# Layer 1's absent-edge mask moves to VectorE with a new order; layer 4 becomes one straight program

**Profile.** The page is one execution under the profiler, slowest core; times in us unless marked ns, Lnnn a source line. Parts: engine busy times, 40 slices in busy tenths (PEclk is TensorE's granted clock), DMA queues, the critical chain, the costliest instruction groups (busy, mean ns, idle before and its releaser), DMA issues. The chain is left out here.

```text
span 3477.6 us, 68687 instructions
## 1 busy us (share of the span) xinstructions
PE 3016.2 (87%) x25224; PEld 2593.4 (75%) x25224; DVE 2430.6 (70%) x5405; ACT 1930.0 (55%) x4008; POOL 540.7 (16%) x433
## 2 busy tenths in 40 slices
PE   4899999999998967999999969999597788779777
PEld 4688877888887856888888857888586667658666
DVE  3888888888888745999999964555446455555655
ACT  3777777777776736999999953333322222222122
POOL 2222232222222210000000001111100110110011
PEclk9999999999999988999999989999798899889888
DMA  4334343333343204555555521221301101110110
GB/s 123 81 80 104 106 108 81 80 80 96 104 110 88 62 30 124 130 128 132 131 132 135 129 72 58 67 68 64 113 31 48 48 6 42 48 48 0 48 48 12
DMA packets 198036, 277.89 MB, mean 80 GB/s; under 512 B 23056, under 2 KB 105616, under 8 KB 197776
## 3 DMA queue, kind: packets, MB, share of 16 engines
q1 hardware_dynamic: 197776, 274.44, 29.2%
HBM read 98.20 MB, written 41.94 MB: 40 GB/s over the span
## 5 line engine op out<-in xcount | busy, mean ns | idle before, releaser
L822 DVE CUSTOM_DVE_ANT_0 l_prob<-l_score_bank,l_bias 128x512 f32<-128x512 f32 x1024 | 692.4, 685 | 125.3 <-PE l_score_bank L629 90.9
L719 ACT ACTIVATE l_prob<-l_prob,l_low 128x512 f32<-128x512 f32 x1024 | 732.3, 719 | 61.2 <-DVE l_low L822 57.4
L636 PE MATMUL l_turn_bank<-l_ident,l_prob 128*128 128x128 f32 x4096 | 613.0, 275 | 9.8 <-DVE l_probT L830 4.3
L636 PEld LDWEIGHTS l_turn_bank<-l_ident,l_prob 128*128 128x128 f32 x4096 | 487.9, 141 | 108.3 <-issue 36.4
L725 ACT ACTIVATE l_probT<-l_turn_bank 128x512 f32<-128x512 f32 x640 | 378.7, 594 | 170.1 <-PE l_turn_bank L636 141.3
L629 PE MATMUL l_score_bank<-l_stack 128*128 128x512 f32 x1024 | 450.7, 465 | 18.1 <-DMA l_stack<-l_parts 13.6
L830 DVE COPY l_probT<-l_turn_bank 128x512 f32<-128x512 f32 x384 | 263.6, 686 | 42.8 <-PE l_turn_bank L636 42.5
L649 PE MATMUL l_mix_bank<-l_probT,l_value 128*32 128x128 f32 x8192 | 281.1, 283 | 0.2 <-ACT l_value L790 0.2
L649 PEld LDWEIGHTS l_mix_bank<-l_probT,l_value 128*32 128x32 f32 x8192 | 217.5, 113 | 49.8 <-issue 45.2
L629 PEld LDWEIGHTS l_score_bank<-l_stack 128*128 128x128 f32 x1024 | 188.4, 193 | 56.6 <-issue 28.0
L213 PE MATMUL l_bank<-l_wdh,l_feats 128*128 128x512 f32 x256 | 108.5, 424 | 137.6 <-PEq L202 137.6
(11 more groups left out here) (287 smaller groups left out, 7497.5 us busy)
## 6 DMA issues: line engine op xcount, KB each, us to landing
l_stack<-l_parts SPq DMA_DIRECT2D x1024, 128.0 KB, 2.4
l_adj<-adj SPq DMA_DIRECT2D x34, 1024.0 KB, 7.0
l_x_sb<-x SPq DMA_DIRECT2D x50, 512.0 KB, 3.9
l_bias<-no_edge SPq DMA_DIRECT2D x34, 512.0 KB, 4.7
x<-l_xres SPq DMA_DIRECT2D x32, 512.0 KB, 3.1
l_hid_in<-x_t SPq DMA_DIRECT2D x18, 512.0 KB, 7.7
no_edge<-l_edge SPq DMA_DIRECT2D x16, 512.0 KB, 8.1
x_t<-l_hid_t SPq DMA_DIRECT2D x16, 512.0 KB, 3.1
```

Of the source, the lines that this page charges most:

```text
L636: mm = pe.transpose(turn_bank[:, n % 2, b * P:(b + 1) * P], prob[:, n % 4, b * P:(b + 1) * P], ident[:])
L719: act.activation(prob[:, n % 4], prob[:, n % 4], ACT.Exp, bias=low[s][:, column(i):column(i) + 1], scale=-1.0, accum_out=total[s][:, colum ...
L822: dve.tensor_tensor_reduce(prob[:, n % 4], score_bank[:, n % SCORES], bias[s][:, q], -HEAD_SCALE, 3e38, ALU.add, ALU.min, low[s][:, column ...
```

**Old kernel.**

| what | before |
|---|---|
| time, median of 3 runs | 3482.2 us |
| profiled execution, its own time / span | 3479.2 us / 3477.6 us |
| granted TensorE clock, mean of the span | 0.936 |
| TensorE busy | 3016.2 us (87%) |
| VectorE busy | 2430.6 us (70%) |
| ScalarE busy | 1930.0 us (55%) |
| GpSimd busy | 540.7 us (16%) |
| VectorE's pass over the adjacency for the bias (line 890), median of 16 | 1.218 us |

**Task.**

```python
# layer 1: pre-norm attention, then an MLP
bias = where(adj > 0, 0.1 * edge * adj, -inf)          # edge is adj here
attn = softmax(q @ k.T / sqrt(HD) + bias)
x1 = x + (attn @ v) @ wo + bo
x = x1 + gelu(ln2(x1) @ w1 + b1) @ w2 + b2
# layers 2 and 3: softmax(where(adj == 0, -inf, scores)) @ v, projection, residual, layer norm
# layer 4
mask = adj[None] == labels[:, None, None, None]         # 4 labels
weight = mask / (sum(mask, -1) + EPS)
agg = einsum('dbmn,bnh->bmdh', weight, hid).reshape(B, N, 4 * H)
out = relu(agg @ Wd.T + bd)
r = sigmoid(out @ Wri.T + bri + hid @ Wrh.T + brh)
z = sigmoid(out @ Wzi.T + bzi + hid @ Wzh.T + bzh)
n = tanh(out @ Wni.T + bni + r * (hid @ Wnh.T + bnh))
y = layer_norm((1 - z) * n + z * hid)
```

**Change tried.** In layer 1 the mask of absent edges is written by VectorE in place of GpSimd, and the orders of all five engines are new; VectorE has the step after the first partial sum of the second MLP half. In layer 3 the loop carries a hint for its back edge. In layer 4 the loop, its barriers and the preparing block are gone: as in layer 1, a pattern per graph is repeated over 16 graphs in one block, each step with a lag, and waits count up over the graphs. The matmuls, activations and vector operations of a graph are the same.

```diff
 ORDERS_0 = { ...
     "dve":
+        ... floa.0+2 row.22+2 row.23+2 sum.0+2 noedge.0+2 floa.1+2 row.24+2 ...
     "pool":
-        hi.6+1 hi.7+1 res.0+1 rstd2.0 noedge.0 hi.0 hi.1 addb2.0 rstd1.0 hi.2 hi.3 hi.4 hi.5
+        res.0+1 rstd2.0 addb2.0 hi.0 hi.1 rstd1.0 hi.2 hi.3 hi.4 hi.5 hi.6 hi.7
...
-                    elif k == "noedge":
-                        adj_loaded.wait(pool, g, 16)
-                        no_edge_stored.wait(pool, g - 1, 16)
-                        pool.tensor_scalar(edge_b[:], adj_sb[:], 0.0, MASKED, ALU.is_equal, ALU.mult)\
-                            .then_inc(no_edge_made.of(g), 1)
+                    elif k == "noedge":
+                        adj_loaded.wait(dve, g, 16)
+                        no_edge_stored.wait(dve, g - 1, 16)
+                        dve.tensor_scalar(edge_b[:], adj_sb[:], 0.0, MASKED, ALU.is_equal, ALU.mult)\
+                            .then_inc(no_edge_made.of(g), 1)
...
-        with nc.Fori(0, graphs // STREAMS) as pair:
+        with nc.Fori(0, graphs // STREAMS, hint_back_edge=True) as pair:
             emit(placed(ORDER_2), pair * STREAMS, (pair * STREAMS + STREAMS) % graphs)
             ph.clear()
...
-ORDER_3 = """ load.0 hold.0 load.1 map0.0 hold.1 map0.1 label0.0 mean0.0 ... norm.1 mask0.0 store.1 mask0.1 """
+ORDERS_3 = {
+    "pe": """
+        label.10+4 label.11+4 adjt.0+3 adjt.1+3 label.12+4 label.13+4 label.14+4 label.15+4 map.0+3 map.1+3
+        turn.0+4 turn.1+4 map.2+3 map.3+3 gate.0+4 gate.1+4 label.0+3 label.1+3 gate.2+4 gate.3+4 label.2+3
+        label.3+3 gate.4+4 label.4+3 label.5+3 label.6+3 label.7+3 gate.5+4 gate.6+4 gate.7+4 map.4+3 map.5+3
+        map.6+3 map.7+3 turnn.0+4 turnn.1+4 label.8+3 label.9+3
+    """,
+    ...
+    "pool": """
+        keep.0+4 keep.1+4 hold.0+2 rstd.0+4
+    """,
+    "sp": """
+        store.0+4 loadadj.0+1 loadhid.0+1
+    """,
+}
...
+        def work(engine):
+            latest = max(late for _, _, late in orders[engine])
+            for k in range(graphs + latest):
+                for kind, i, late in orders[engine]:
+                    if 0 <= k - late < graphs:
+                        yield kind, i, k - late
...
-        emit(merged(prepare, 1), None, 0)
         ph.clear()
-        with nc.Fori(0, graphs // STREAMS) as pair:
-            emit(placed(ORDER_3), pair * STREAMS, (pair * STREAMS + STREAMS) % graphs)
-            ph.clear()
```

More of the change, by code:

```diff
@@ L88 @@
     "pe": """
[L89 to L98, removed]
+        mix.1+2 score.13+2 turn.9+2 score.14+2 turn.10+2 turnb.0+2 turnb.1+2 turn.11+2 score.15+2 turn.12+2
@@ L102 @@
[L102 to L106, removed]
@@ new lines @@
+        mask.0+2 copy.14+2 stats1.0+2 row.18+2 row.19+2 lo.0+2 lo.1+2 norm1.0+2 lo.2+2 row.20+2 row.21+2 lo.3+2
+        copy.17+2 copy.19+2 floa.0+2 row.22+2 row.23+2 sum.0+2 noedge.0+2 floa.1+2 row.24+2 row.25+2 copy.22+2
+        lo.4+2 lo.5+2 row.26+2 row.27+2 lo.6+2 qlo.0+2 qlo.1+2 sum.1+2 lo.7+2 row.28+2 row.29+2 edge.0+2
+        copy.24+2 edge.1+2 row.30+2 row.31+2 copy.27+2 inv.0+1 sum.2+2 edge.2+2 row.0+1 sum.3+2 copy.29+2
+        row.1+1 row.2+1 edge.3+2 scale.0+1 row.3+1 scale.1+1 row.4+1 row.5+1 mixlo.0+1 mixlo.1+1 row.6+1
@@ L124 @@
+        loadx.0+1 stack1.0+1 stack1.2+1
     """,
@@ L168 @@
 """
[L170 to L175, removed]
+ORDERS_3 = {
[5 more added lines that the diff above has]
+    """,
+    "act": """
+        adjc.0+3 adjc.1+3 maphi.0+3 maphi.1+3 agghi.0+4 agghi.1+4 maphi.2+3 sigmoid.0+4 maphi.3+3 tanh.0+4
+        sigmoid.1+4 sigmoid.2+4 sigmoid.3+4 maphi.4+3 fhi.0+2 tanh.1+4 maphi.5+3 maphi.6+3 fhi.1+2 maphi.7+3
+    """,
+    "dve": """
+        count.3+4 mean.12+4 mean.13+4 mean.14+4 mean.15+4 mask.0+3 agglo.0+4 maplo.0+3 agglo.1+4 maplo.1+3
+        maplo.2+3 maplo.3+3 mask.1+3 count.0+3 mean.0+3 reset.0+4 mean.1+3 mean.2+3 candin.0+4 mask.2+3 mean.3+3
+        change.0+4 count.1+3 mean.4+3 mean.5+3 mean.6+3 mask.3+3 mean.7+3 new.0+4 reset.1+4 candin.1+4 maplo.4+3
+        flo.0+2 change.1+4 maplo.5+3 new.1+4 maplo.6+3 maplo.7+3 flo.1+2 stats.0+4 cast.0+2 count.2+3 mean.8+3
+        mean.9+3 mean.10+3 mean.11+3 norm.0+4
+    """,
+    "pool": """
+        keep.0+4 keep.1+4 hold.0+2 rstd.0+4
+    """,
+    "sp": """
+        store.0+4 loadadj.0+1 loadhid.0+1
+    """,
+}
 class Phase:
@@ L1233, in gated_phase @@
[L1233 to L1240, removed]
@@ L1491, in gated_phase, with steps @@
-        emit(merged(prepare, 1), None, 0)
+        def steps(k, per):
+            return Steps(ph.sems(k), per, graphs)
+        adj_loaded, hid_loaded = steps("adj_loaded", 16), steps("hid_loaded", 16)
+        adj_cast, adj_turned, adj_ready = steps("adj_cast", 1), steps("adj_turned", 2), steps("adj_ready", 2)
+        feats_hi, feats_lo, held = steps("feats_hi", CT), steps("feats_lo", CT), steps("held", 1)
+        map_done, map_hi, map_lo = (steps(k, 2 * NT) for k in ("map_done", "map_hi", "map_lo"))
@@ new lines, in gated_phase @@
+        masked, counted = steps("masked", LABELS), steps("counted", 2 * LABELS)
+        averaged, added = steps("averaged", LABELS * NT), steps("added", LABELS * NT)
+        agg_turned, agg_hi, agg_lo = (steps(k, CT) for k in ("agg_turned", "agg_hi", "agg_lo"))
+        gate_done, gate_ready = steps("gate_done", 4 * CT), steps("gate_ready", 2 * CT)
+        reset_done, cand_in, cand_ready, kept = (steps(k, CT) for k in ("reset_done", "cand_in", "cand_ready", "kept"))
+        blended, new_turned = steps("blended", 2 * CT), steps("new_turned", 2)
@@ new lines, in gated_phase, with _ @@
+        stats_done, rstd_done = steps("stats_done", 2 * NT), steps("rstd_done", 2)
+        normed, finished, stored = steps("normed", NT), steps("finished", NT), steps("stored", 16)
+        def work(engine):
[4 more added lines that the diff above has]
+                        yield kind, i, k - late
+        with nc.Block(no_gpsimd_drain=True) as block:
+            @block.sync
+            def _(sp):
+                for k, i, g in work("sp"):
+                    s = g % STREAMS
+                    if k == "loadadj":
+                        adj_cast.wait(sp, g - STREAMS, 1)
+                        sp.dma_start(adj_sb[s][:], rows(adj[g])).then_inc(adj_loaded.of(g), 16)
+                    elif k == "loadhid":
+                        held.wait(sp, g - STREAMS, 1)
+                        feats_lo.wait(sp, g - STREAMS, CT)
+                        sp.dma_start(hid_in[s][:], hid_t[g].rearrange("(c p) n -> p c n", p=P))\
+                            .then_inc(hid_loaded.of(g), 16)
+                    elif k == "store":
+                        finished.wait(sp, g, NT)
+                        sp.dma_start(rows(out[g]), acc[s][:]).then_inc(stored.of(g), 16)
+                for g in range(graphs - STREAMS, graphs):
+                    stored.wait(sp, g, 16)
+            @block.gpsimd
+            def _(pool):
+                for k, i, g in work("pool"):
+                    s = g % STREAMS
+                    if k == "hold":
+                        hid_loaded.wait(pool, g, 16)
+                        kept.wait(pool, g - STREAMS, CT)
+                        pool.tensor_copy(hid[s][:], hid_in[s][:]).then_inc(held.of(g), 1)
+                    elif k == "keep":
+                        held.wait(pool, g, 1)
+                        cand_in.wait(pool, g, i + 1)
+                        gate_ready.wait(pool, g, 2 * i + 2)
+                        pool.tensor_tensor(new_t[s][:, i], hid[s][:, i], gate_z[s][:, i], ALU.mult)\
+                            .then_inc(kept.of(g), 1)
+                    elif k == "rstd":
+                        stats_done.wait(pool, g, 2 * NT)
+                        pool.tensor_scalar(veps[s][:], mean_var[s][:, :, 1], EPS, 1.0, ALU.add, ALU.mult)\
+                            .then_inc(rstd_done.of(g), 1)
+                        rstd_done.wait(pool, g, 1)
+                        pool.tensor_tensor(rstd[s][:], veps[s][:], power[:], ALU.pow).then_inc(rstd_done.of(g), 1)
+            @block.tensor
+            def _(pe):
+                for k, i, g in work("pe"):
+                    s = g % STREAMS
+                    if k == "adjt":
+                        adj_cast.wait(pe, g, 1)
+                        cand_in.wait(pe, g - STREAMS, CT)
+                        for t in (2 * i, 2 * i + 1):
+                            for q in range(NT):
+                                at = t % 2 * N + q * P
+                                mm = pe.transpose(bank[s][:, 2 + i].bitcast(BF16)[:, at:at + P],
+                                                  adj_b[s][:, q, t * P:(t + 1) * P], ident_b[:])
+                        mm.then_inc(adj_turned.of(g), 1)
+                    elif k == "map":
+                        half, t = divmod(i, NT)
+                        feats_hi.wait(pe, g, CT)
+                        feats_lo.wait(pe, g, CT)
+                        if half:
+                            added.wait(pe, g, NT + t + 1)
```

(171 more changed lines are left out.)

276 lines of the change are left out of this document (22 added, 254 removed).

**After the run.** The edit saved 6.4% of the run time.

The changed kernel takes 3261.3 us (median of 4 runs, 3256.5 to 3267.2) against 3482.8 us (median of 4 runs): ratio 0.9363, 95% interval 0.9342 to 0.9383. The profiled execution has a span of 3254.7 us, 222.9 less than before.

The account below looks back on a forecast made before the run. The prediction took TensorE to bound the kernel where its program lets it. Layer 4's 140, layer 1's 60 and layer 3's 6 sum to 206 us off 3482, so about 3278 us, range 3230 to 3335.

Parts of the forecast that it names:

- TensorE is idle at the loop's turns, and another graph's matmuls can fill them: Layer 4: TensorE idles 191 us, nearly all at loop turns, 137.6 us at the barrier; a straight program fills them.
- The rival that the prediction named: Layer 4: single-graph pattern stalls TensorE 14 us in each of 16 graphs; about 3,500 us; chance of slower 0.03.
- Layer 4 brings 140 us: Layer 4: the stretch falls from 878 to 756 us, by 122, and the turn ahead gives some 17 more.
- a busy share of 94% from layer 2: Layer 4: reaching layer 2's busy share, TensorE's 686.80 us of work take 731 us.
- 25 us for the half-empty ends of layer 4's pattern: Layer 4: about 25 us added for a half-empty first and last pattern and waits of one graph's chain.
- the turn ahead: Turn ahead of layer 4's 878 us stretch: its removal gives some 17 us.
- GpSimd's mask stretches the normalization that TensorE waits for: Layer 1: beside GpSimd's 7.17 us mask, VectorE's normalization averages 1613 ns a piece, median 401; TensorE waits 95.8 us.
- Layer 1 brings 60 us of TensorE's 95.8 us of waits, since other waits will take part: Layer 1: moving the mask to VectorE, at 1.2 us a graph there, saves 60 us of the 95.8.
- The hint returns 6 us in layer 3: Layer 3: turns cost TensorE 17.9 us in all; a hint can return about 6 of these.

**Why the prediction was right.**

It said 3278 us (its sum, 206 off 3482, gives 3276), in a range of 3230 to 3335, and the kernel takes 3261.3, from 3482.8. The main cause, with the number that shows it: layer 4's straight program lets TensorE work through what had been the turns of the loop. With layer 4 alone changed the kernel took 3306.2 us, and layer 4's stretch 836 us in place of 1011, which is 175 of the 222 us. Nearly all the rest, 48 us, is layer 1's.

- **TensorE is idle at the loop's turns, and another graph's matmuls can fill them.** Right. Before, TensorE stood 18.47 us at one turn, of which the normalization and VectorE's masks made 16.4; after, its idle time in layer 4 is 38 us in place of 193. When the interleaving was cut every 4 graphs, with no barrier, each seam cost 27.4 us; with the interleaving kept and barriers put in, each barrier cost 7 to 9. Both are part of what a turn cost, 18.6 us of waiting and about 24 in all; how they share it can't be had from these runs by subtraction, since the loop's barrier stood behind a tail that was open anyway. But the turns were not nearly all of layer 4's idle time, as the prediction had it: of the 193 us 130.2 stood at the barrier and 41.9 in short waits inside the merged order, of which the new pattern left 27.4. The rival that the prediction named, a pattern that stalls TensorE for 14 us a graph, did not come: between 2600 and 3200 us TensorE was idle for 10.8 us in 12 graphs, 0.9 each.
- **Layer 4 brings 140 us.** Too small: 175. The term that was mis-sized is TensorE's idle time. The prediction took a busy share of 94% from layer 2, read from 1260 to 2000 us, and added 25 us for the half-empty ends of layer 4's pattern. But that window holds the start of layer 2, with waits of 21.3, 11.2 and 4.6 us; in its middle layer 2 was busy for 99.7%:

```profile
1400.00:1950.00 550.00, 548.37 (x6253) 469.16 (x6252) 506.76 (x1306) 505.46 (x1202) 44.52 (x38) 1.00 0.53 132
```

So the ends were counted twice: the sum left 69 us of idle time, and 38 came, with 98% busy in the steady part. The sum also kept TensorE's 686.80 us of work as they were. Before, the products behind a turn ran at granted clock 0.50, and without the turns all of layer 4's work fell by 12 us. Against these stands the turn ahead, put at 17 us: that wait had been 7.3, and the way from layer 3 to the first product became 8 us shorter.

- **GpSimd's mask stretches the normalization that TensorE waits for.** Right, and shown from both sides: moving only the mask took the kernel from 3482 to 3377.1 us; giving it back to GpSimd in the changed kernel took it from 3261.3 to 3318.8.
- **Layer 1 brings 60 us of TensorE's 95.8 us of waits, since other waits will take part.** Near the 48 measured, but by luck, as two errors stand against each other. The mask's move alone shortened layer 1 by 101 us, and no other wait took part of that: 74 are TensorE's idle time, and 27 are the same matmuls at a higher granted clock (0.98 for 0.95), which the prediction had not counted. The 95.8 us were misread in part: two waits at the layer's start, 20.6 and 5.5 us, belong to another normalization, and only 69.7 us, 14 waits of 5.0, stood at the stretched pieces. With the mask moved these 14 were all gone. And 53 us were given back by a thing that the prediction had not read: the new order issues the stack copies (of the query and key parts) of heads 1 and 3 and the load of x ahead of head 0, which TensorE needs first. With these five steps in the order of their use the kernel took 3205.8 us, and layer 1 was 51 us shorter.
- **The hint returns 6 us in layer 3.** Wrong: TensorE's waits at layer 3's 8 turns were 17.9 us before and 18.8 with the hint, and layer 3 took 382.5 and 383.7 us.

The gain in the profiled executions came out 17 us above the sum (222.9 for 206), since 35 us too little in layer 4 stand against 12 too much in layer 1 and 7 in layer 3. That the errors stand against each other is luck.

**What to carry to other kernels.**

Where a loop's turn shows the main engine at a barrier, look at what the last engine does in that time: a tail of another engine is won back by interleaving the next item's work, and a cheaper barrier or branch would not touch it (16.4 of 18.5 us at the turn shown here). When an order is generated anew, read the DMA queue's sequence against the first use of each copy; here eight copies and a load ahead of the copy that was needed first cost half of what the mask's move had brought in layer 1 (51 of 101 us). When a busy share is carried over from another stage, read it in that stage's middle, or its start and end are counted twice. A slow GpSimd instruction off the critical path still matters if VectorE has an SBUF-to-SBUF step beside it that the main engine waits for.

**What the runs showed of the hardware that was not expected.**

- A wait of TensorE cost more than its length: 2.0 us a graph for the stack copies lengthened a graph by 3.15 us, with the granted clock at 0.98 in place of 1.00; and taking away 74 us of idle time in layer 1 shortened the same 10552 matmuls by 27 us more, at granted clock 0.98 for 0.95.
- A barrier of all engines that cuts an interleaved program cost 7 to 9 us, where one behind a finished tail showed 2.
- In the two experiments that cut layer 4's straight program (the pattern begun anew every 4 graphs, and the barriers) layer 1, with the same instructions as in the changed kernel, took 10 and 14 us more; TensorE's wait for the stack copies was 47.7 and 49.0 us there for 43.3. What moved it was not tried; the changed kernel's own four runs span 10.7 us, and the one profiled was the shortest.
